# The first table's load in halves on both DMA queues, with later loads made to wait and the matmuls reordered

**Trace summary.** How to read it: one execution, slowest core, us unless ns; L and a number is a source line. 1 busy time by engine, 2 the same in 40 slices (tenths; PEclk the granted TensorE clock), 3 DMA queues, 4 the chain that set the end, 5 groups by cost and what they waited for, 6 DMA issues and landing times.

```text
span 105.5 us, 2876 instructions
## 1 busy us (share of the span) xinstructions
PE 99.2 (94%) x992; PEld 70.1 (66%) x996; DVE 76.1 (72%) x199; ACT 42.1 (40%) x100; POOL 63.2 (60%) x72
## 2 busy tenths in 40 slices
PE   4969999999999999999899999999999999996991
PEld 4914445454545544454796658999899999995780
DVE  5469999999999999999957940089709960199401
ACT  2750495432231504050707816089109931194020
POOL 3677777777777777777777777777777730000000
DMA  0979986575565898932112111221112110000000
GB/s 13 228 261 371 376 301 159 216 166 200 120 233 103 272 354 300 377 120 61 51 51 57 53 51 51 75 59 53 55 52 60 50 50 6 0 0 0 6 0 1
DMA packets 7073, 13.21 MB, mean 125 GB/s; under 512 B 2049, under 2 KB 4354, under 8 KB 7058
## 3 DMA queue, kind: packets, MB, share of 16 engines
q1 hardware_dynamic: 3506, 6.77, 19.3%
q0 software_dynamic: 2080, 4.26, 14.6%
q10 hardware_dynamic: 1472, 1.99, 5.6%
HBM read 13.02 MB, written 0.00 MB: 123 GB/s over the span
## 4 chain that ended last, share of the span: by engine, by line
PE 85%; DMA 4%; ACT 4%; SPq 1%; issue 1%; DVE 1%; DVEq 0%; ACTq 0%
PE pZ L337 15%; PE pZ L319 13%; PE pZ L314 13%; PE pZ L309 13%; PE pT L288 5%; PE pH L384 5%; DMA raw<-small 4%; PE pH L367 3%; ACT zT L532 3%; PE pT L367 3%; PE pG L367 3%; PE pH L356 2%; PE pG L384 2%; PE pG L309 1%; PE pG L356 1%
## 5 line engine op out<-in xcount | busy, mean ns | idle before, releaser
L271 POOL DMA_INDIRECT rows<-tbl,idx x65 | 62.4, 959 | 21.4 <-issue 19.5
L472 DVE TENSOR_SCALAR hot<-ids_all,row_s 128x512 bf16<-128x512 int16 x78 | 25.5, 396 | 1.4 <-DMA ids_all<-ids_small 1.4
L532 ACT ACTIVATE vec<-pZ 128x512 f32<-128x512 f32 (+1 forms) x8 | 10.4, 1304 | 30.2 <-PE pZ L319 30.2
L532 ACT ACTIVATE zT<-pZ 30x96 f32<-30x96 f32 (+2 forms) x56 | 13.3, 237 | 16.2 <-PE pZ L337 15.4
L482 DVE COPY zT<-pZ 30x96 f32<-30x96 f32 (+1 forms) x16 | 4.2, 260 | 17.1 <-PE pZ L337 17.0
L309 PE MATMUL pZ<-hot,raw 128*128 128x512 bf16 x61 | 15.2, 386 | 1.1 <-DMA raw<-small 1.0
L337 PE MATMUL pZ<-vec 128*64 128x54 f32 x512 | 15.8, 223 | 0.4 <-ACT vec L532 0.4
L337 PEld LDWEIGHTS pZ<-vec 128*64 128x64 f32 x512 | 15.3, 138 | 1.2 <-issue 1.1
L314 PE MATMUL pZ<-hot,rest 128*128 128x512 bf16 x63 | 15.1, 379 | 0.1
L319 PE MATMUL pZ<-hot,low 128*128 128x512 bf16 x64 | 15.1, 379 | 0.0
L461 DVE TENSOR_TENSOR rest<-raw 128x1024 f32<-128x1024 f32 x10 | 12.6, 1264 | 0.9 <-DMA raw<-small 0.9
(11 more groups left out here) (55 smaller groups left out, 78.2 us busy)
## 6 DMA issues: line engine op xcount, KB each, us to landing
raw<-small SPq DMA_DIRECT2D x9, 512.0 KB, 6.0
rows<-tbl SPq DMA_DIRECT2D x128, 0.5 KB
ids_all<-ids_small SPq DMA_DIRECT2D x9, 128.0 KB, 5.4
rows<-tbl,idx POOLq DMA_INDIRECT x65, 3.6
w1z_s<-w1z ACTq DMA_DIRECT2D x1, 768.0 KB, 7.0
w_s<-w ACTq DMA_DIRECT2D x1, 512.0 KB, 4.7
raw<-small SPq DMA_DIRECT2D x1, 384.0 KB, 4.6
dnT<-dense SPq DMA_DIRECT2D x1, 256.0 KB, 6.7
```

The lines of the kernel that those rows point to most:

```text
L271: pool.indirect_dma_start(rows[:, t, f, :], None, tables[f], bass.IndirectOffsetOnAxis(ap=idx[:, t, f:f + 1], axis=0)).then_inc(got[t][c], 16)
L472: dve.tensor_scalar(hot[:, n % RING, :], ids_all[:, o, :], row_s[:, k:k + 1], None, ALU.is_equal).then_inc(hot_done, 1)
L532: return act.activation(to, of, ACT.Copy)
```

**Old kernel.**

| what | value |
| --- | --- |
| time, median of 3 runs | 106.93 us (106.82 to 107.09) |
| time of the profiled execution | 107.2 us |
| its span in the profile | 105.5 us |
| TensorE clock granted | 1.00 |
| PE busy | 99.2 us, 94% of the span |
| DVE busy | 76.1 us, 72% |
| POOL busy | 63.2 us, 60% |
| ACT busy | 42.1 us, 40% |
| chain that ended last | PE 85%, DMA 4%, ACT 4% |
| moved by DMA in the first five slices of 2.64 us | 13, 228, 261, 371, 376 GB/s |

**Reference program.**

```python
def reference(r_dense, ids, tbl_0, ..., tbl_25, W_top1, b_top1, W_top2, b_top2, W_top3):
    # r_dense 512x128, ids 512x26, tables 1000 to 125000 rows of 128, float32
    e = jnp.stack([tbl_0[ids[:, 0]], ..., tbl_25[ids[:, 25]]], axis=1)
    T = jnp.concatenate([r_dense[:, None, :], e], axis=1)      # 512 x 27 x 128
    Z = jnp.einsum('bnd,bmd->bnm', T, T)
    z = Z[:, iu0, iu1]                                         # 351 pairs above the diagonal
    h = jnp.concatenate([z, r_dense], axis=1)                  # 512 x 479
    h = jnp.maximum(h @ W_top1 + b_top1, 0.0)                  # 479 -> 512
    h = jnp.maximum(h @ W_top2 + b_top2, 0.0)                  # 512 -> 256
    return h @ W_top3                                          # 256 -> 1
```

**Patch.** The load of parts 2 to 7 of the first table is split by partitions: 0 to 63 stay on SyncE's queue, 64 to 127 go on ScalarE's, behind the first ids row. On SyncE's queue the third table's load waits for the first half of the first subtraction, the fourth's for the first lowest-part matmul, and the dense input and the ids of the fetched column go behind the third table. VectorE subtracts the first table's middle parts in two halves. TensorE takes, for the first table, high parts 0 to 6, middle parts 0 to 3, high part 7, middle parts 4 to 7, and then the lowest; for all other tables the order is unchanged.

```diff
--- before.py
+++ after.py
@@ -228,16 +228,21 @@
 
             sp.dma_start(idx[0:H, :, :], ids[0:H]).then_inc(ids_in, 16)
             sp.dma_start(raw[:, 0, 0:HEAD, :], small[0][:, 0:HEAD, :]).then_inc(head_in, 16)
-            sp.dma_start(raw[:, 0, HEAD:HR, :], small[0][:, HEAD:HR, :]).then_inc(raw_in[0], 16)
+            sp.dma_start(raw[0:H, 0, HEAD:HR, :], small[0][0:H, HEAD:HR, :]).then_inc(raw_in[0], 16)
             for o in range(1, NH):
                 sp.dma_start(ids_all[:, o:o + 1, :], ids_small[:, o:o + 1, :]).then_inc(ids_all_in[o], 16)
                 if o >= RAW:
 
                     sp.wait_ge(picked, (o - RAW) * HR + 1)
+                elif o == 2:
+
+                    sp.wait_ge(rest_done, 1)
+                elif o == 3:
+
+                    sp.wait_ge(picked, 1)
                 sp.dma_start(raw[:, o % RAW, :, :], small[o]).then_inc(raw_in[o % RAW], 16)
-                if o == 1:
+                if o == 2:
                     sp.dma_start(dnT[:, :], dense).then_inc(dense_in, 16)
-                if o == 2:
                     sp.dma_start(own_idx[:, :], own_ids).then_inc(own_ids_in, 16)
                 if o == RAW:
                     sp.wait_ge(own_ids_in, 16)
@@ -288,36 +293,56 @@
                     last = pe.transpose(pT[n % 2][:, k, :], rows[:, t, f, :], ident[:, :])
                 last.then_inc(turned, 1)
 
-            def pick_rows(o, a, b):
-
-                if 4 <= o < NH - SPLIT:
-
-                    pe.wait_ge(pick_kept, o - 3)
-                if o:
-                    pe.wait_ge(raw_in[o % RAW], 16 * (o // RAW + 1))
+            def high(o, k, a, b):
+                n = o * HR + k
+                if o == 0 and k >= HR - OWN:
+
+                    pe.wait_ge(own_done, k - (HR - OWN) + 1)
                 else:
-                    pe.wait_ge(head_in, 16)
-                for k in range(HR):
-                    if o == 0 and k == HEAD:
-                        pe.wait_ge(raw_in[0], 16)
-                    n = o * HR + k
-                    if o == 0 and k >= HR - OWN:
-
-                        pe.wait_ge(own_done, k - (HR - OWN) + 1)
-                    else:
-                        pe.wait_ge(hot_done, n + 1 - (OWN if o else 0))
-                    pe.matmul(pick(o, a, b), upper(raw[:, o % RAW, k, :]), hot[:, n % RING, a:b],
-                              start=(k == 0), stop=False)
-                pe.wait_ge(rest_done, o + 1)
-                for k in range(HR):
-                    n = o * HR + k
-                    pe.matmul(pick(o, a, b), upper(rest[:, o % 2, k, :]), hot[:, n % RING, a:b],
-                              start=False, stop=False)
+                    pe.wait_ge(hot_done, n + 1 - (OWN if o else 0))
+                pe.matmul(pick(o, a, b), upper(raw[:, o % RAW, k, :]), hot[:, n % RING, a:b],
+                          start=(k == 0), stop=False)
+
+            def middle(o, k, a, b):
+                pe.matmul(pick(o, a, b), upper(rest[:, o % 2, k, :]), hot[:, (o * HR + k) % RING, a:b],
+                          start=False, stop=False)
+
+            def lowest(o, a, b):
                 pe.wait_ge(low_done, o + 1)
                 for k in range(HR):
-                    n = o * HR + k
-                    pe.matmul(pick(o, a, b), low[:, o % 2, k, :], hot[:, n % RING, a:b],
+                    pe.matmul(pick(o, a, b), low[:, o % 2, k, :], hot[:, (o * HR + k) % RING, a:b],
                               start=False, stop=(k == HR - 1)).then_inc(picked, 1)
+
+            def pick_rows(o, a, b):
+
+                if 4 <= o < NH - SPLIT:
+
+                    pe.wait_ge(pick_kept, o - 3)
+                pe.wait_ge(raw_in[o % RAW], 16 * (o // RAW + 1) + (16 if o % RAW == 0 else 0))
+                for k in range(HR):
+                    high(o, k, a, b)
+
+                pe.wait_ge(rest_done, o + 2)
+                for k in range(HR):
+                    middle(o, k, a, b)
+                lowest(o, a, b)
+
+            def pick_first():
+
+                pe.wait_ge(head_in, 16)
+                for k in range(HR - 1):
+                    if k == HEAD:
+
+                        pe.wait_ge(raw_in[0], 32)
+                    high(0, k, 0, B)
+                pe.wait_ge(rest_done, 1)
+                for k in range(HR // 2):
+                    middle(0, k, 0, B)
+                high(0, HR - 1, 0, B)
+                pe.wait_ge(rest_done, 2)
+                for k in range(HR // 2, HR):
+                    middle(0, k, 0, B)
+                lowest(0, 0, B)
 
             def dots(t):
 
@@ -390,7 +415,10 @@
             for n in range(WARM):
                 pe.matmul(pT[0][:, 0, :], ident[:, :], ident[:, :], start=True, stop=True)
             for o in range(NH - SPLIT):
-                pick_rows(o, 0, B)
+                if o:
+                    pick_rows(o, 0, B)
+                else:
+                    pick_first()
                 for t, c in behind(o):
                     turn(t, c)
             turn(1, 1)
@@ -450,17 +478,19 @@
         def _(dve):
             def split(o):
 
-                if o:
-                    dve.wait_ge(raw_in[o % RAW], 16 * (o // RAW + 1))
-                else:
+
+                if o == 0:
                     dve.wait_ge(head_in, 16)
-                    dve.wait_ge(raw_in[0], 16)
+                dve.wait_ge(raw_in[o % RAW], 16 * (o // RAW + 1) + (16 if o % RAW == 0 else 0))
                 if o >= 2:
 
                     dve.wait_ge(picked, (o - 1) * HR)
-                dve.tensor_tensor(rest[:, o % 2, :, :], raw[:, o % RAW, :, :], upper(raw[:, o % RAW, :, :]),
-                                  ALU.subtract).then_inc(rest_done, 1)
-                dve.wait_ge(rest_done, o + 1)
+
+                step = HR if o else HR // 2
+                for k in range(0, HR, step):
+                    of = raw[:, o % RAW, k:k + step, :]
+                    dve.tensor_tensor(rest[:, o % 2, k:k + step, :], of, upper(of), ALU.subtract).then_inc(rest_done, 1)
+                dve.wait_ge(rest_done, o + 2)
                 dve.tensor_tensor(low[:, o % 2, :, :], rest[:, o % 2, :, :], upper(rest[:, o % 2, :, :]),
                                   ALU.subtract).then_inc(low_done, 1)
 
@@ -578,6 +608,7 @@
 
             act.dma_start(idx[H:P, :, :], ids[H:P]).then_inc(ids_in, 16)
             act.dma_start(ids_all[:, 0:1, :], ids_small[:, 0:1, :]).then_inc(ids_all_in[0], 16)
+            act.dma_start(raw[H:P, 0, HEAD:HR, :], small[0][H:P, HEAD:HR, :]).then_inc(raw_in[0], 16)
             act.wait_ge(ids_all_in[0], 16)
             act.wait_ge(rows_done, 1)
             for k in range(OWN):
```

More of the change, by code:

```diff
@@ L289, in turn @@
                 last.then_inc(turned, 1)
+            def high(o, k, a, b):
[10 more added lines that the diff above has]
+            def lowest(o, a, b):
+                pe.wait_ge(low_done, o + 1)
+                for k in range(HR):
+                    pe.matmul(pick(o, a, b), low[:, o % 2, k, :], hot[:, (o * HR + k) % RING, a:b],
+                              start=False, stop=(k == HR - 1)).then_inc(picked, 1)
             def pick_rows(o, a, b):
@@ L295, in pick_rows @@
                     pe.wait_ge(pick_kept, o - 3)
-                if o:
-                    pe.wait_ge(raw_in[o % RAW], 16 * (o // RAW + 1))
-                else:
-                    pe.wait_ge(head_in, 16)
+                pe.wait_ge(raw_in[o % RAW], 16 * (o // RAW + 1) + (16 if o % RAW == 0 else 0))
                 for k in range(HR):
-                    if o == 0 and k == HEAD:
-                        pe.wait_ge(raw_in[0], 16)
-                    n = o * HR + k
-                    if o == 0 and k >= HR - OWN:
-                        pe.wait_ge(own_done, k - (HR - OWN) + 1)
-                    else:
-                        pe.wait_ge(hot_done, n + 1 - (OWN if o else 0))
-                    pe.matmul(pick(o, a, b), upper(raw[:, o % RAW, k, :]), hot[:, n % RING, a:b],
-                              start=(k == 0), stop=False)
-                pe.wait_ge(rest_done, o + 1)
-                for k in range(HR):
-                    n = o * HR + k
-                    pe.matmul(pick(o, a, b), upper(rest[:, o % 2, k, :]), hot[:, n % RING, a:b],
-                              start=False, stop=False)
-                pe.wait_ge(low_done, o + 1)
-                for k in range(HR):
-                    n = o * HR + k
-                    pe.matmul(pick(o, a, b), low[:, o % 2, k, :], hot[:, n % RING, a:b],
-                              start=False, stop=(k == HR - 1)).then_inc(picked, 1)
+                    high(o, k, a, b)
+                pe.wait_ge(rest_done, o + 2)
+                for k in range(HR):
+                    middle(o, k, a, b)
[14 more added lines that the diff above has]
+                lowest(0, 0, B)
             def dots(t):
```

**Outcome.** The kernel needs nearly the same time, 0.46% more.

The change makes the kernel slower by half a per cent: the ratio to the kernel before is 1.0046, with a 95% interval from 1.0028 to 1.0064, which is 0.49 us of 107.03 us. The medians of 22 runs each are 107.71 us after and 107.03 us before; they lie further apart than the ratio because the ratio leaves disturbed runs out. The prediction was 106.5 us and faster.

A forecast was written before the change was run, and what follows sets the result against it. The prediction took the load of the first table's last six parts to bound the kernel at the start: 1.0 us gained there, 0.4 us kept at the end, 106.93 - 0.4 = 106.5 us, range 105.8 to 107.0 us.

The forecast's parts named there:

- The load's arrival: First table's last six parts: with half the load on ScalarE's queue, landing near 5.8 us, about 1.1 us earlier.
- the rest of the forecast: After the load's arrival: first table ends about 1.0 us earlier than 11.91 us, of which 0.4 us is kept at the end.
- The step that failed: At the start: 0.65 MB moved by 5.3 us, about both ids loads, first ids row and first table, so landing near 5.8 us.
- The gates and the order of the matmuls: Third and fourth loads start near 7 and 9 us, wanted past 16 and 22 us; middle parts ready near 6.8 us, no gap.
- The cap at the end: Last gather lands at 86.6 us, TensorE takes it at 87.05 us; only about 0.4 us of the gain is kept.
- head start: TensorE's gain at the start, 1.0 us; what exceeds about 0.4 us is spent waiting for the last gather.
- The other side: Early transfers delay GpSimd's first gathers by some 0.8 us: last row at 87.4 us, time 107.3 us; slower by over 0.3%: 0.09.

**Why the prediction was wrong.**

**The load's arrival was forecast the wrong way round, and this is the main error.** The forecast was that the last six parts of the first table, split over two queues, land near 5.8 us, 1.1 us earlier. They landed at 7.41 us, 0.50 us later than before, and the kernel is 0.49 us slower (ratio 1.0046, 1.0028 to 1.0064): put into the rest of the forecast, an arrival 0.50 us later gives just that. The main cause is the split of this load by partition halves over the two queues: made alone in the kernel before, it gave a ratio of 1.0048 (1.0025 to 1.007) and a last half at 7.24 us; with the load whole again and everything else of the change kept, the ratio was 0.9999 (0.9977 to 1.0021) and the load was there at 6.54 us.

**The step that failed set bytes against a rate.** It took the 0.65 MB that all transfers together had moved by 5.3 us in the kernel before as enough for the first table, and expected the empty room of a second queue to let it in by 5.8 us. The same numbers, put to the kernel before, give 5.3 us as well, where the load landed at 6.91 us; the sum was already refuted by the row beside it. By the packet sizes in the traces, three quarters of the load's bytes had started by 5.3 us before the change and only two thirds after it. Its last packet ended at 6.42 us after the change and 6.56 us before, and its completion came 0.99 us behind that packet, and 0.35 us before the change. This wait between last byte and completion has no term in the forecast. Bytes moved say little of it: from 4.5 to 7.5 us the DMA engines moved 833 KB after the change against 678 KB before, and the load was complete later all the same. The Trainium skill, "DMA: Bandwidth & Descriptors", section "Issuing engines are not separate DMA queues", says that transfers started by different engines run on the same 16 DMA engines and interleave, and that issuing from several engines saves only the time to issue. The trace agrees in so far as ScalarE's queue, on which nothing followed this half, brought the load no earlier arrival.

**How the load is cut decides, and not the second queue as such.** With both halves in one queue the last came at 6.66 us and the time was that of before (0.9997, 0.9971 to 1.0023). On two queues but cut by parts, so that each load covers all 128 partitions with packets of 1.5 KB and not 3 KB, it came at 6.31 us, 0.23 us earlier than as one load with the rest of the change kept (6.54 us), and the kernel was faster than before (0.997, 0.9947 to 0.9993). The Trainium skill, "SBUF — State Buffer", section "Door 1: The DMA port swizzle", says that partitions 0 to 63 lie behind 8 of the 16 DMA ports and 64 to 127 behind the other 8. Quarters that give either queue both halves fit it (all there at 6.79 us, ratio 1.0008, 0.9976 to 1.004), but halves in shorter packets of 1.5 KB came as early (6.75 us; their time, 1.0025, 0.9998 to 1.0052, is not told from no change nor from the full loss), so these runs don't show that the ports are the reason. In every kernel with the load cut, on one queue or two, the completion came 0.61 to 1.04 us after the last of the load's packets, against 0.35 us with the load whole. What makes it lag, and why the partition halves in 3 KB packets on two queues had their bytes in no earlier than 6.21 and 6.42 us where the other cuts had them by 6.06 us, is open.

**The gates and the order of the matmuls were judged rightly, as harmless.** The third and fourth tables, now asked for at 8.23 and 10.90 us and not near 7 and 9 us as forecast, made nobody wait, and the order of high and middle parts left no gap: from its first matmul on the load to the end of the first table TensorE took 4.92 us, and 4.96 us before. (The forecast had the middle parts ready at 6.8 us, just as TensorE ends five high parts; at the pace of its own row, six in 1.47 us from 5.85 us on, five end at 7.1 us. There is no gap either way.) Together these parts of the change gain or lose less than the 0.2% that the run with the load whole again could measure.

**The cap at the end was not reached.** The forecast let the gathers swallow a head start of more than 0.4 us. There was no head start to swallow, so this stays unproven. The last gather was issued at 83.66 us and not at 84.24 us, mostly since one early gather whose issue took 1.78 us before took 0.94 us now, so the cap itself would have moved by 0.58 us. That the gathers could gain in this way was foreseen; with the load late it was worth nothing.

**The other side was named by the wrong path.** The strongest way to a slower kernel was said to be a delay of GpSimd's first gathers. Their issues became quicker, and the delay came to the very load that the change meant to hasten.

**What to carry to other kernels.**

Read a load's arrival from the row of that load, and test any estimate by bytes and rate on the kernel before first: if it gives another time there than the trace, it can't price the change. An engine waits for a load's completion and not for its last byte, and here cutting the load up put the two further apart. When a load is to be split over two queues, try the cut that leaves all 128 partitions in each load, and measure both cuts alone; here they lay 1.10 us apart in arrival and on opposite sides of no change. A start that is hastened by half a microsecond must still find the next engine ready to use it.

**What the runs showed of the hardware.**

In the profiles in which the load came earliest, TensorE's first matmuls on it were slow. After an arrival at 6.31 us (halves by parts on two queues) the first four of its matmuls of 512 columns started 0.40 to 0.43 us apart, and after one at 6.54 us (the load whole, the rest of the change kept) the first three did so at 0.40 us. After arrivals at 6.66 us and later they started 0.21 to 0.23 us apart, and five took 1.25 us. 512 columns in 0.43 us are 1.2 GHz and in 0.21 us 2.4 GHz, so these are the two levels of its clock. The granted clock reads 1.00 in all those windows, but the traces of five kernels hold the instant from which the full clock was granted: 7.66 us with the halves by parts and 7.35 us with the load whole, just where the spacing changes, and 6.56 us (short packets), 4.99 us (quarters) and 4.88 us (the split alone). In the windows ahead of it the 1.00 stands for no record.

TensorE's work up to 4.8 us had been the same in all of them: warm-up matmuls from 1.44 us on, which started 0.21 us apart, where four of the same form late in the kernel before took 0.61 us together. In the two slow profiles the next two matmuls, of 512 columns, started 0.43 us apart. So the clock had not fallen in the idle time of 0.28 and 0.51 us before the slow matmuls; it had not risen yet. The instant of its rise differed by 2.8 us between the five executions, and nothing here shows what sets it. In those two profiles the slow matmuls cost 0.63 us (1.88 against 1.25) and 0.36 us (1.61 against 1.25). That all executions of these kernels pay this is not shown: the profiled one with the halves by parts took 107.28 us, and the median of its kernel is 106.93 us.

A gather's issue on GpSimd takes 0.94 us as a rule. One in the kernel before took longer while the first tables were coming in:

```profile
7.26 1.78 POOL L271 DMA_INDIRECT rows<-tbl,idx  x1 [0.30 <-issue]
```

After the change, and with the split alone in the kernel before, none took more than 1.14 us; in the other kernels the longest took 1.14 to 1.55 us. The last gather was issued 0.58 us earlier after the change than before. As the split alone keeps all the early loads of the kernel before, these alone don't explain the long issue, and none of these runs shows what does. No kernel here was held up by its gathers, so what such an issue costs at the end wasn't measured.
